# Spreading a pair's selection work over four chunks, and interleaving the experts of an MLP's second layer

**Trace summary.** One profiled execution on the slowest core, in us unless ns is written; L12 is line 12 of the kernel. 1 busy time (PEld: TensorE's weight loads), 2 busy tenths in 40 slices (PEclk: granted clock), 3 DMA queues, 4 the chain that ended last, 5 costly groups with the idle time before them and its releaser, 6 DMA issues. The chain is left out here.

```text
span 3928.7 us, 155295 instructions
## 1 busy us (share of the span) xinstructions
PE 3695.3 (94%) x52686; PEld 2845.5 (72%) x52686; DVE 3393.9 (86%) x11800; ACT 3389.0 (86%) x7065; POOL 3072.2 (78%) x3753
## 2 busy tenths in 40 slices
PE   8999999999999999999999999999999999999571
PEld 5777777777777777777777777777777777777351
DVE  7888889988998889889898889988898898998661
ACT  7999988999899989999888898999898998899320
POOL 6888878888888878888887788888787887888406
PEclk9999999999999999999999999999999999999785
DMA  4555555555555545555555555555555555556451
GB/s 134 155 152 152 152 146 144 151 151 155 142 146 153 155 140 152 148 155 151 143 150 142 148 147 142 147 152 155 142 149 148 153 153 142 146 152 186 155 202 48
DMA packets 372586, 583.06 MB, mean 148 GB/s; under 512 B 89136, under 2 KB 91760, under 8 KB 372400
## 3 DMA queue, kind: packets, MB, share of 16 engines
q1 hardware_dynamic: 367024, 572.44, 51.3%
q0 software_dynamic: 4096, 8.32, 0.8%
q10 hardware_dynamic: 1280, 0.53, 0.1%
HBM read 173.05 MB, written 138.94 MB: 79 GB/s over the span
## 5 line engine op out<-in xcount | busy, mean ns | idle before, releaser
L558 POOL TENSOR_SCALAR tn<-arena_a,rstd,nmr 128x128 f32<-128x128 f32 x2048 | 898.9, 453 | 432.9 <-DVE nmr L873 414.4
L743 ACT ACTIVATE arena_b<-arena_d,nmr,rstd 128x128 f32<-128x128 f32 x2048 | 845.2, 489 | 173.6 <-DVE nmr L873 170.1
L582 POOL TENSOR_TENSOR rstd<-vareps,minus_half 128x8 f32<-128x8 f32 (+1 forms) x521 | 849.5, 1631 | 12.2 <-DVE vareps L904 12.1
L570 POOL TENSOR_TENSOR arena_a<-arena_d,bp_sb 128x512 f32<-128x512 f32 x512 | 654.8, 1279 | 63.2 <-POOL tn L558 8.4
L589 POOL TENSOR_TENSOR arena_c<-arena_c,rc 128x512 f32<-128x512 f32 x512 | 541.8, 1058 | 170.3 <-DVE rc L958 170.3
L694 PE MATMUL bank<-wp_sb,oT 128*128 128x128 f32 x4096 | 554.5, 279 | 57.8 <-ACT oT L752 57.0
L850 DVE TENSOR_TENSOR arena_a<-bank,arena_a 128x512 f32<-128x512 f32 x512 | 349.3, 682 | 272.3 <-PE bank L694 271.3
L660 PE MATMUL bank<-arena_b,w_sb 128*128 128x512 f32 x1024 | 577.1, 645 | 1.0 <-ACT arena_b L762 1.0
L653 PE MATMUL bank<-arena_b,arena_c 128*32 128x128 f32 x16384 | 547.3, 274 | 8.2 <-DMA arena_b<-arena_c 7.8
L694 PEld LDWEIGHTS bank<-wp_sb,oT 128*128 128x128 f32 x4096 | 507.4, 195 | 63.7 <-ACT oT L752 63.7
L639 PE MATMUL bank<-arena_a,arena_b 128*32 128x128 f32 x16384 | 551.1, 276 | 2.2 <-ACT bank L766 2.2
(11 more groups left out here) (137 smaller groups left out, 6834.5 us busy)
## 6 DMA issues: line engine op xcount, KB each, us to landing
arena_d<-in_x SPq DMA_DIRECT2D x512, 256.0 KB
arena_a<-arena_b SPq DMA_DIRECT2D x2048, 64.0 KB
arena_b<-arena_c SPq DMA_DIRECT2D x2048, 64.0 KB, 2.0
out<-arena_a SPq DMA_DIRECT2D x512, 256.0 KB, 3.0
arena_a<-in_L_ffn_weight SPq DMA_DIRECT2D x40, 256.0 KB, 7.4
arena_b<-in_L_ffn_weight SPq DMA_DIRECT2D x40, 256.0 KB, 5.6
w1h<-in_L_ffn_weight SPq DMA_DIRECT2D x24, 256.0 KB, 4.2
w2h<-in_L_ffn_weight SPq DMA_DIRECT2D x24, 256.0 KB, 4.6
```

The costliest lines, as they stand in the source:

```text
L558: ins = pool.tensor_scalar(tn[k][:, C * j:C * j + C], t[:, C * j:C * j + C], rstd[i][:, 4 + j:5 + j], nmr[i][:, 4 + j:5 + j], ALU.mult, AL ...
L570: pool.tensor_tensor(b, xin[(u - XT) % 4].rearrange("p (j c) -> p j c", j=J), bp_sb[:, :].unsqueeze(1).to_broadcast([P, J, C]), ALU.add)\
L582: pool.tensor_tensor(rstd[i][:, lo:hi], vareps[i][:, lo:hi], minus_half[:, lo:hi], ALU.pow)\
L743: ins = nc.scalar.activation(xn[i][:, C * j:C * j + C], xin[(u - XN) % 4][:, C * j:C * j + C], ACT.Identity, bias=nmr[i][:, j:j + 1], scal ...
```

**Starting point.**

| what | value |
|---|---|
| time, median of 3 runs | 3923.59 us (3922.44 to 3925.48) |
| profiled execution, its own time | 3930.42 us |
| its span | 3928.7 us |
| TensorE busy | 3695.3 us (94%) |
| VectorE busy | 3393.9 us (86%) |
| ScalarE busy | 3389.0 us (86%) |
| GpSimd busy | 3072.2 us (78%) |
| DMA, mean over the span | 148 GB/s |
| first matmul of the MLP's first layer in the chain of waits | 3723.63 us |
| last output copy of the MLP ends | 3826.2 us |
| fetch of the experts' outputs from HBM in the chain | 4.29 us from 3830.01 us |
| bias addition behind it (VectorE) | 1.24 us from 3834.33 us |
| first scatter of GpSimd in the chain | 3845.68 us |

**Task.**

```python
x = x + window_attention(layernorm(x))        # 16 images of 128x128 rows, C = 128; windows of 4x4 rows, 4 heads
t = to_tokens(x)                              # (B=16, S=16384, 128)
n = layernorm(t)
probs = softmax(n @ gate_w.T + gate_b, axis=1)            # over the tokens, for each of 64 experts
topv, topi = top 8 tokens of each (image, expert)
pooled = sum over k of topv * n[topi]                     # (B, 64, 128)
h = gelu([pooled, 1] @ weight1)                           # per expert, 129 -> 512
o = [h, 1] @ weight2                                      # per expert, 513 -> 128
t[topi] += topv * o                                       # scattered back
```

**Patch.** In the loop, a pair's steps lie in four unrolled chunks rather than two. The candidates are asked for in slot 2 rather than 0; marking, statistics and pooling are cut into pieces, each in a slot of its own; the gathers start in slot 10 rather than 3. In the MLP, experts are taken in a permuted order, so that the four experts of a half group fall in four column quarters of TensorE, and consecutive matmuls of the second layer alternate between the quarters; the bias comes by a matmul. ScalarE copies the next group's hidden rows ahead of the output copies; one copy and two stores replace four and four, and the outputs are fetched back in four parts as they are done. The candidates of the last pair are moved by ScalarE's queue, and half a selection is put ahead of that pair's ranking.

```diff
             for g in range(PAIRS):
                 first = 8 * g
                 if g:
-                    for c in range(first, first + 2):
+                    for c in range(first, first + 4):
                         for u in range(CH):
                             step(CH * c + 2 * CH + u, u, lambda k: True, c)
                             pair_step(CH * (c - first) + u, g - 1)
-                    first += 2
+                    first += 4
...
+        def expert(i):
+
+            return 16 * (i // 16) + 4 * (i % 4) + (i % 16) // 4
...
                 def pair_step(at, b):
-                    if 3 <= at < 3 + K8:
-                        gather(pool, b, at - 3)
-                    if at == CH + 6:
+                    if 10 <= at < 10 + K8:
+                        gather(pool, b, at - 10)
+                    if at == 2 * CH + 4:
                         rstd_of_pair(pool, b)
...
                 def pair_step(at, b):
-                    if at == 2:
+                    if at == 5:
                         exp_of_maxima(act, b)
-                    if at == 3:
+                    if at == 6:
                         exp_of_tops(act, b)
...
                 def pair_step(at, b):
-                    if at == 0:
+                    if at == 2:
                         rank_chunks(dve, b)
-                    if at == 1:
+                    if at == 3:
                         find_tops(dve, b)
+                    if at == 5:
                         mark_tops(dve, b)
-                    if at == 2:
+                    if at == CH:
+                        mark_tokens(dve, b)
+                    if at == CH + 1:
                         tokens_of_tops(dve, b)
-                    if at == 3:
+                    if at == CH + 2:
                         weigh_chunks(dve, b)
-                    if at == 5:
+                    if at == CH + 3:
                         weigh_tops(dve, b)
-                    if at == CH + 3:
-                        stats_of_rows(dve, b)
-                    if at == CH + 5:
+                    if at == 2 * CH:
+                        stats_of_rows(dve, b, 0)
+                    if at == 2 * CH + 2:
+                        stats_of_rows(dve, b, 1)
+                    if at == 2 * CH + 3:
                         aggregate_stats(dve, b)
-                    if at == CH + 7:
-                        pool_rows(dve, b)
+                    if at == 2 * CH + 5:
+                        coefs_of_rows(dve, b)
+                    if 3 * CH <= at < 3 * CH + 4:
+                        pool_rows(dve, b, at - 3 * CH)
...
-                for g in range(NE):
+                def copy_hidden(g):
+
                     for h in range(2):
                         act.wait_ge(h_done, 2 * g + h + 1)
                         if g:
                             act.wait_ge(h_turned, 2 * (g - 1) + h + 1)
                         nc.scalar.activation(h_rows[h][:, :], ps_h[h][:, :], ACT.Copy).then_inc(h_copied, 1)
...
+                    act.wait_ge(h_biased, g + 1)
+                    nc.scalar.activation(hid[g % 2][:, :], hid[g % 2][:, :], ACT.Gelu).then_inc(h_ready, 1)
+                    if g + 1 < NE:
+                        copy_hidden(g + 1)
...
                         act.wait_ge(o_done, g + 1)
-                        if big >= 2:
-                            act.wait_ge(o_stored[big % 2], 64)
-                        for q in range(4):
-                            nc.scalar.activation(outs[big % 2][32 * q:32 * q + B, :, :].rearrange("p a o -> p (a o)"),
-                                                 ps_e[big % 2][32 * q:32 * q + B, :], ACT.Copy).then_inc(o_copied, 1)
-                        act.wait_ge(o_copied, 4 * (big + 1))
-                        for q in range(4):
-                            act.dma_start(expert_dram[:, 16 * big + q:16 * big + 16:4, :],
-                                          outs[big % 2][32 * q:32 * q + B, :, :]).then_inc(o_stored[big % 2], 16)
+                        nc.scalar.activation(outs[big % 2][0:112, :], ps_e[big % 2][0:112, :], ACT.Copy)\
+                            .then_inc(o_copied, 1)
+                        act.wait_ge(o_copied, big + 1)
+                        rows = expert_dram[:, 16 * big:16 * big + 16, :].rearrange("b (q l) o -> q b (l o)", q=4)
+                        act.dma_start(rows[0:3], outs[big % 2][0:96, :]).then_inc(o_stored, 16)
+                        act.dma_start(rows[3, 0:B], outs[big % 2][96:112, :]).then_inc(o_stored, 16)
+                fetch_rows(3)
...
-                    for m in range(8):
-                        e = 8 * g + m
-                        pe.wait_ge(w2_loaded[e % RING // 2], 32 * (e // RING + 1))
-                        q, col = e % 4, (e % 16) // 4
+                    for hf in range(2):
+                        col = 2 * (g % 2) + hf
+                        for q in range(4):
+                            e = expert(8 * g + 4 * hf + q)
+                            pe.matmul(ps_e[big % 2][32 * q:32 * q + 32, C * col:C * col + C],
+                                      ident[0:E, e:e + 1].to_broadcast([E, 32]), b2_sb[0:E, :],
+                                      start=True, stop=False, skip_group_check=True)
+                        for i in range(8 * g + 4 * hf, 8 * g + 4 * hf + 4, 2):
+                            pe.wait_ge(w2_loaded[i % RING // 2], 32 * (i // RING + 1))
                         for a in range(J):
-                            ins = pe.matmul(ps_e[big % 2][32 * q:32 * q + B, C * col:C * col + C],
-                                            hid[g % 2][:, (J * m + a) * B:(J * m + a + 1) * B],
-                                            w2_slot(e)[:, C * a:C * a + C], start=(a == 0), stop=(a == J - 1))
+                            for q in range(4):
+                                i, at = 8 * g + 4 * hf + q, (J * (4 * hf + q) + a) * B
+                                wide = 32 if q < 3 else B
+                                ins = pe.matmul(ps_e[big % 2][32 * q:32 * q + wide, C * col:C * col + C],
+                                                hid[g % 2][:, at:at + wide],
+                                                w2_slot(i)[:, C * a:C * a + C], start=False, stop=(a == J - 1),
+                                                skip_group_check=True)
                     ins.then_inc(o_done, 1)
```

More of the change, by code:

```diff
@@ L59, in metaformer_layer @@
     out_blk = out_rows.rearrange("(n p j) c -> n p (j c)", p=P, j=J)
-    expert_dram = nc.dram_tensor("expert_rows", (B, E, C), F32, kind="Internal").ap()
+    expert_dram = nc.dram_tensor("expert_rows", (32, E, C), F32, kind="Internal").ap()
     ctx = ExitStack()
@@ L230, in metaformer_layer @@
         toku_ready = sem("toku_ready")
-        gathers_in = [sem(f"gathers_in{b}") for b in range(PAIRS)]
+        gathers_in = [sem(f"gathers_in{i}") for i in range(2)]
         g_var_ready = sem("g_var_ready")
@@ L276, in load_w1 @@
         def load_w1(sp, e):
-            sp.dma_start(w1_slot(e), weight1[e, 0:C, :]).then_inc(w1_loaded[e % RING // 2], 16)
+            sp.dma_start(w1_slot(e), weight1[expert(e), 0:C, :]).then_inc(w1_loaded[e % RING // 2], 16)
         def load_w2(sp, e):
-            sp.dma_start(w2_slot(e), weight2[e, 0:HID, :].rearrange("(p a) o -> p (a o)", a=J))\
+            sp.dma_start(w2_slot(e), weight2[expert(e), 0:HID, :].rearrange("(p a) o -> p (a o)", a=J))\
               .then_inc(w2_loaded[e % RING // 2], 16)
@@ L316, in gather @@
                                     bass.IndirectOffsetOnAxis(ap=toku[:, n:n + 1], axis=0))\
-                .then_inc(gathers_in[b], 16)
+                .then_inc(gathers_in[k // 4], 16)
         def rstd_of_pair(pool, b):
@@ L359, in mark_tops, with mark_tokens @@
                                    top_f[:, of_pair(b)].unsqueeze(2).to_broadcast([P, K8, 64]), ALU.is_equal))
+        def mark_tokens(dve, b):
             kept(dve)
@@ L385, in weigh_tops, with stats_of_rows @@
             kept(dve)
-        def stats_of_rows(dve, b):
-            dve.wait_ge(gathers_in[b], K8 * 16)
-            for n in range(K8 * b, K8 * b + K8):
+        def stats_of_rows(dve, b, half):
+            dve.wait_ge(gathers_in[half], 64 * (b + 1))
+            for n in range(K8 * b + 4 * half, K8 * b + 4 * half + 4):
                 ins = dve.bn_stats(g_raw[:, n, :], gathered[:, n, :])
@@ L402, in aggregate_stats, with coefs_of_rows @@
                .then_inc(g_var_ready, 1)
-        def pool_rows(dve, b):
+        def coefs_of_rows(dve, b):
             n = of_pair(b)
@@ L413, in pool_rows @@
             keep(dve.tensor_reduce(g_off[:, b:b + 1], g_mean[:, n], X, ALU.add))
-            kept(dve)
+        def pool_rows(dve, b, part):
             dst = pooled[:, C * b:C * b + C]
-            for k in range(K8):
+            for k in range(2 * part, 2 * part + 2):
                 n = K8 * b + k
+                kept(dve)
                 if k == 0:
@@ L425, in pool_rows @@
```

(117 more changed lines are left out.)

1 line of the change is left out of this document (removed).

**After the run.** New time over old: 0.9719, so faster.

| | before | after |
|---|---|---|
| time, median of 4 runs | 3923.22 us | 3815.05 us |
| range of the runs | 3922.44 to 3925.48 | 3812.58 to 3816.48 |
| ratio | | 0.9719 (0.9703 to 0.9734) |
| last output projection of the main loop begins (TensorE) | 3668.6 us | 3573.9 us |
| first matmul of the MLP's first layer | 3723.6 us | 3628.7 us |

The four lower lines are read from the two profiled executions. The loop ends 94.7 us earlier; the selection of the last pair takes as long as before (55.0 and 54.8 us); from the MLP's first matmul to the first scatter it is 115.6 us before and 94.0 us after; the scatter behind is unchanged. So in the traces some 95 us come from the loop and 21 from the MLP. That is 116 us where the medians differ by 108: the profiled execution of the kernel before took 3930.4 us, 7 us above its median, that of the changed kernel 3814.1 us.

A forecast was written before the change was run, and what follows sets the result against it. TensorE was taken to pace the main loop, and weight streaming soon to limit the MLP. From 3923.6 us, 57 (loop) and 23 (MLP) were subtracted for 3843.6 us; predicted 3843 us, 8 in 10 between 3808 and 3880.

The forecast's parts named there:

- TensorE paces the loop and loses time at the start and at the end of a pair: Main loop: TensorE, busy throughout when undisturbed, loses 12 us per pair at two places, 84 us for seven pairs.
- VectorE's wait for the candidates: First slot of a pair: VectorE waits about 7 us; TensorE loses 4.03 us busy time, about 1.8 us by clock.
- the lump of pooling: End of a pair: behind eight-row pooling in one lump, TensorE loses 2.81 us and about 3.4 us by clock.
- The two costs add: Main loop: losses at a pair's start and behind its pooling together make 12 us per pair, 84 us for seven.
- Two thirds of the 84 us come back: Main loop: later candidate request and pooling in four pieces win back 57 us of the seven pairs' loss.
- the discount: Main loop: only two thirds counted, since VectorE has about a tenth of a slot free and more chunks are unrolled.
- The MLP gains 23 us: MLP: 13 us from moving the hidden copy ahead, some 4 us from final fetch and bias, perhaps a shorter second layer.
- the weights soon limit it: MLP: weights already stream at 288 GB/s, so a faster MLP soon waits for them; 23 us counted in all.
- The 4 us of the final fetch: End of the MLP: the final fetch and bias shrink by some 4 us.
- The strongest rival: Main loop: VectorE saturates over four chunks, each pair loses twice its 12 us, 84 us more, 3985 us; slower given 0.04.

**Why the prediction was right, and where its steps were off.**

The kernel went from 3923.2 to 3815.1 us (ratio 0.9719, 0.9703 to 0.9734), 108 us, where 80 us were forecast as 57 in the loop and 23 in the MLP, in a range of 3808 to 3880 us. The main cause is the loop: around a pair's selection steps VectorE no longer stands waiting and no longer falls behind, so TensorE hardly stands idle there. With the loop's pair steps alone put back where they were, the kernel took 3904.8 us, so the loop's rearrangement is worth 89.7 us; what remains is the MLP's, 18.5 us by the medians and 21 us by the ratio. The trace shows it by the distance between the first candidate reads of two pairs of images, eight chunks: 455.3 us before, 443.2 us after, against 441.1 us for eight chunks without pair work.

- **TensorE paces the loop and loses time at the start and at the end of a pair, 12 us per pair.** Right, and a little low: by the distances a pair cost 14.2 us before, and 13.1 us with the old loop and the new MLP.
- **At the start, VectorE's wait for the candidates costs 5.8 us.** Right: with the request alone put back to the slot in which the transfer starts, VectorE waited 50.0 us at seven places, a pair took 6.3 us longer, and the kernel 44.8 us.
- **At the end, the lump of pooling costs 6.2 us.** Wrong in its cause: a lump does not cost that by itself. With the pooling alone in one slot again the kernel took 8.3 us longer, 1.4 us per pair. With the candidates still late but all steps packed in two chunks, pooling in a lump among them, a pair took 7.9 us longer. What counts is what stands around the lump: in the two dense chunks VectorE was busy for 20.00 of 20 us in one window, TensorE had begun to lose time before the pooling, and lost 2.78 of 20 us behind it. Spread over four chunks, the pair work cost 2.1 us per pair. How the 7.9 us divide between density and lump was not measured.
- **The two costs add.** Not quite: 6.3 us and 7.9 us one at a time, 11.0 us together. That one loss hides part of the other while VectorE works off a backlog is a reading; no run shows it.
- **Two thirds of the 84 us come back, as the pieces will still jostle.** This is the term that was mis-sized: more than four fifths came back. By the traces of the two kernels a pair fell by 12.1 us, 85 us for seven; against the old loop with the new MLP it fell by 11.0 us, 77 us for seven. The forecast was 57 us, and the discount had no row behind it.
- **A gain that was not forecast, and was luck.** Before, one of the loops had five returns to its top at which VectorE stood 4 us each, and that pair took 466.3 us instead of 455.3, 11 us more (12.8 us with the old loop and the new MLP). After the change no loop has them. That is not a merit of the spreading: the waits are there or not by where the loop lies in VectorE's program. With 44 idle instructions put ahead of the loop, the changed kernel took 3913.1 us, 98 us more, and VectorE's waits of this kind rose from 9.6 to 110.5 us. Nearly the whole gain can be lost that way.
- **The MLP gains 23 us, and the weights soon limit it.** The sum was near, its parts less so. From the first matmul to the last output copy it went from 102.6 to 81.5 us, 21 us. The 4 us of the final fetch did not come: from the last copy to the first matmul behind the fetch it is 9.4 us before and 8.9 after, with a 5.53 us store in the chain of waits where 1.73 us stood. What the reordered copies and the alternating quarters gave each was not taken apart. The first limit met was not the weights but VectorE's selection, busy for 18.98 of 20 us and on the chain of waits; with half of the selection left out the last output copy came only 3.7 us sooner, and then TensorE stood 2.8 us for weights.

So the 28 us by which the kernel came out below the forecast are 20 us from the discount and 13 us from the loop's returns, less some 4 us that the MLP fell short. The time would have been in the range without the luck too.

The strongest rival, that VectorE would be full over all four chunks and each pair lose twice as much, is refuted by the distance of 443.2 us.

**What to carry to other kernels.**

When side work is laid into a saturated pipeline, compare the distance between its occurrences with the same number of undisturbed rounds: the difference (here 14.2 us per pair) is the whole prize, and it is better evidence than a discount by feel. Ask for a transferred tile some slots after its transfer begins, and give the helper engine as many rounds as its free share needs; whether a piece is a lump matters less than what stands around it (here 1.4 us against 7.9). A difference of a few per cent between two kernels with hardware loops is not proof of a better schedule until the waits at the loops' returns have been compared, and the packets of instructions in the list of DMA queues tell such a loop from one that stays loaded.

**What the runs showed of the hardware.**

A loop's return to its top cost VectorE either at most 0.4 us or some 4 us (up to 6.7 us in one loop), with the same body and by its position alone. The windows around the waits of the first and the fourth of the five loops, each with its length, the busy time of TensorE, its weight loads, VectorE, ScalarE and GpSimd, the granted clock, the DMA share and GB/s:

```profile
835.00:1035.00 200.00, 190.90 (x2650) 147.23 (x2643) 165.08 (x580) 173.13 (x362) 150.11 (x188) 0.96 0.49 139
...
2205.00:2405.00 200.00, 194.84 (x2836) 150.49 (x2831) 177.73 (x617) 183.17 (x385) 158.34 (x197) 1.00 0.53 147
```

In the fourth, where the waits cost half of what they lasted, the clock stayed at full; in the first, where they cost more than they lasted, TensorE stood idle for 9.1 instead of 5.2 us of 200 and the clock averaged 0.96, worth some 8 us (4% of 200) by an estimate from that row. The loop of the kernel before, where five waits cost 11 us of the 20 they lasted, is like the fourth (1.00 in 2055:2375). What made TensorE's idle time differ was not tried.

The second layer of a group took less time than its instruction count tells. Timeline of TensorE in the MLP after, and the windows of its two lines:

```profile
3656.56 1.93 PE L1307 MATMUL bank<-arena_b,oT 128*32 128x128 f32 x32
...
3665.65 1.07 PE L1307 MATMUL bank<-w2h,oT 128*32 128x128 f32 x32
```

```profile
3656.56:3658.49 1.93, 1.93 (x40) 1.45 (x40) 1.82 (x4) 0.33 (x1) 0.00 (x0) 0.50 1.05 402
3665.65:3666.72 1.07, 1.07 (x40) 0.87 (x40) 1.00 (x3) 0.39 (x1) 0.00 (x0) 1.00 1.05 385
```

Half a group's 32 matmuls took 1.07 us at full clock. Before, a group's 64, four in a row in each quarter, took 4.04 us, also at full clock, so 2.02 us for 32. Besides the order the new matmuls differ in width (32 columns of the hidden tile in three of four, 16 before), and the two were not taken apart. The Trainium skill's "TensorEngine Tiling (Array Packing)", section "Tiling Modes", says that tiles work independently and in parallel; the 1.07 us agree with that. The first of the two lines is the same work behind 2.89 us in which TensorE waited for ScalarE: its granted clock was 0.50, the lower of the two levels, and it took 1.93 us. So most of that gain goes where TensorE has had to wait.
